# Last graph convolution: all gathers first, all scatters behind them, results kept in the gathered rows

## The diff under test

In layer 5 GpSimd issues all 196 gathers and then all 196 scatters, instead of a scatter eight tiles behind each gather. VectorE writes the result of tile n over the gathered rows of tile n in `state`, and no longer into the ring `out_h`, so its wait for a scattered row of the ring goes. Scatter n reads from `state` and waits, besides the result, for the scatter 14 before it.

```diff
@@ -1222,15 +1221,15 @@
                 def scatter(n):
                     wait_for(pool, out_set, n + 1)
                     pool.indirect_dma_start(self.out[:, :], bass.IndirectOffsetOnAxis(ap=self.end_idx[:, n:n + 1], axis=0),
-                                            out_h[:, n % RING, :], None, bounds_check=NP - 1,
+                                            state[:, n, :], None, bounds_check=NP - 1,
                                             oob_is_err=False).then_inc(scattered[n % RING], 16)
 
-                for n in range(TILES + PUT):
-                    if n < TILES:
-                        gather(n)
-                    if last_layer and n >= PUT:
-                        scatter(n - PUT)
+                for n in range(TILES):
+                    gather(n)
                 if last_layer:
+                    for n in range(TILES):
+                        wait_for(pool, scattered[n % RING], 16 * (n // RING))
+                        scatter(n)
                     for r in range(RING):
                         pool.wait_ge(scattered[r], 16 * TURNS)
 
@@ -1289,11 +1288,9 @@
                         s, r = n % PS, n % RING
                         v.wait_ge(p_done, n + 1)
                         v.wait_ge(res_set, part_of(n) + 1)
-                        if last_layer:
-                            wait_for(v, scattered[r], 16 * (n // RING))
-                        else:
+                        if not last_layer:
                             wait_for(v, out_stored[r // U], 16 * (n // RING))
-                        nc.vector.scalar_tensor_tensor(out=out_h[:, r, :], in0=p_ps[s][:, 0:P], scalar=self.isd_col[:, n:n + 1],
+                        nc.vector.scalar_tensor_tensor(out=state[:, n, :] if last_layer else out_h[:, r, :], in0=p_ps[s][:, 0:P], scalar=self.isd_col[:, n:n + 1],
                                                        in1=res[:, r, :], op0=ALU.mult, op1=ALU.add).then_inc(out_set, 1)
```

More of the change, by code:

```diff
@@ L47 @@
 PART = 4
-PUT = 8
 HALF = TILES // 2
```

## The computation

```python
def _graph_conv(h, edge_fea, src, dst, inv_sqrt_deg, W, b, residual, act):
    m = h[src] + edge_fea
    agg = jax.ops.segment_sum(m, dst, num_segments=h.shape[0])
    rst = agg @ W + b
    rst = rst * inv_sqrt_deg
    if residual:
        rst = rst + h
    if act:
        rst = jax.nn.relu(rst)
    return rst

h = jnp.maximum(_layernorm(x, axis=-1), 0.0)
h = _graph_conv(h, edge_fea, src, dst, inv_sqrt_deg, W0, b0, True, True)
h = _graph_conv(h, edge_fea, src, dst, inv_sqrt_deg, W1, b1, True, True)
h = _graph_conv(h, edge_fea, src, dst, inv_sqrt_deg, W2, b2, False, False)
x = x + h
```

## Baseline

| | before |
|---|---|
| time, median of 3 runs | 2482.4 us (2481.82 to 2486.69) |
| profiled execution, its time | 2480.54 us |
| its span | 2478.8 us |
| GpSimd busy | 1749.8 us, 71% |
| layer 4's gathers | from 1695.1 us |
| layer 5's first gather and last scatter start | 1960.77 us, 2475.52 us |

### Its profile

One profiled execution on the slowest core, in us unless ns is written; L12 is line 12 of the kernel. 1 busy time (PEld: TensorE's weight loads), 2 busy tenths in 40 slices (PEclk: granted clock), 3 DMA queues, 4 the chain that ended last, 5 costly groups with the idle time before them and its releaser, 6 DMA issues. The chain is left out here.

```text
span 2478.8 us, 42810 instructions
## 1 busy us (share of the span) xinstructions
PE 1826.1 (74%) x9807; PEld 1525.2 (62%) x9807; DVE 1784.0 (72%) x6878; ACT 1257.1 (51%) x3557; POOL 1749.8 (71%) x1778
## 2 busy tenths in 40 slices
PE   5978898499999997999999956775666544444443
PEld 4766777278888886888888845554555433333332
DVE  6989999588888886888999957776777533333333
ACT  5989999444444434777777734443444311111110
POOL 7777777777777757777444157776777677777777
PEclk9999999799999998999999977666667655555555
DMA  9999998556666644455655457775555422222221
GB/s 208 255 270 286 337 368 310 208 173 206 204 202 203 202 157 169 165 194 179 212 190 183 158 177 229 228 215 159 172 176 172 137 81 80 82 82 74 82 82 54
DMA packets 293035, 453.76 MB, mean 183 GB/s; under 512 B 49248, under 2 KB 187262, under 8 KB 292788
## 3 DMA queue, kind: packets, MB, share of 16 engines
q1 hardware_dynamic: 227778, 363.33, 45.7%
q0 software_dynamic: 59648, 85.12, 12.3%
q10 hardware_dynamic: 5362, 2.57, 0.5%
HBM read 275.70 MB, written 193.30 MB: 189 GB/s over the span
## 5 line engine op out<-in xcount | busy, mean ns | idle before, releaser
L1276 DVE TENSOR_TENSOR_SCAN c_agg_t<-joins,c_agg_t,c_t_ps 128x128 f32<-128x128 uint8 x585 | 278.2, 476 | 456.2 <-PE c_t_ps L1336 453.3
L1334 PE MATMUL c_t_ps<-ident,state 128*128 128x128 f32 x588 | 245.8, 418 | 461.0 <-DMA state<-h_table,slot_idx 374.3
L1314 ACT ACTIVATE c_shift_ps<-gb,isd_col 128x128 f32<-128x128 f32 x588 | 187.5, 357 | 698.0 <-DVE c_res L1285 695.4
L1218 POOL DMA_INDIRECT state<-h_table,slot_idx x392 | 395.0, 1008 | 140.8 <-issue 104.5
L1334 PEld LDWEIGHTS c_t_ps<-ident,state 128*128 128x128 f32 x588 | 110.0, 187 | 551.7 <-DMA state<-h_table,slot_idx 451.2
L858 PE MATMUL r_y_ps<-w,r_ht_masked 128*128 128x256 f32 x1568 | 374.5, 382 | 19.0 <-DVE r_msg L788 18.9
L1126 PE MATMUL r_y_ps<-w,r_ht_masked 128*128 128x256 f32 x1568 | 372.4, 381 | 0.0
L1343 PE MATMUL c_p_ps<-gw,c_agg_t 128*128 128x128 f32 x1176 | 347.8, 394 | 21.8 <-DVE c_out_h L1296 20.7
L858 PEld LDWEIGHTS r_y_ps<-w,r_ht_masked 128*128 128x128 f32 x1568 | 284.4, 191 | 53.4 <-issue 22.6
L947 POOL DMA_INDIRECT r_src_p<-px_table,state_idx x196 | 198.4, 1012 | 167.9 <-PE r_t_ps L1136 118.2
L1343 PEld LDWEIGHTS c_p_ps<-gw,c_agg_t 128*128 128x128 f32 x1176 | 282.2, 295 | 51.9 <-DVE c_agg_t L1276 31.5
(11 more groups left out here) (136 smaller groups left out, 4273.8 us busy)
## 6 DMA issues: line engine op xcount, KB each, us to landing
px_table<-x_ring SPq DMA_DIRECT2D x98, 512.0 KB, 11.5
c_edge<-in_edge SPq DMA_DIRECT2D x84, 448.0 KB
x_ring<-in_x SPq DMA_DIRECT2D x98, 256.0 KB
result<-res_ring SPq DMA_DIRECT2D x98, 256.0 KB
h_table<-h_ring SPq DMA_DIRECT2D x98, 256.0 KB, 9.3
r_dst_bc<-dst_f SPq DMA_DIRECT2D x56, 448.0 KB, 7.0
r_pair_bc<-pairs SPq DMA_DIRECT2D x56, 448.0 KB
px_table<-r_pair SPq DMA_DIRECT2D x28, 896.0 KB, 4.5
```

The lines of the kernel that those rows point to most:

```text
L1218: pool.indirect_dma_start(state[:, n, :], None, source[:, :], bass.IndirectOffsetOnAxis(ap=idx[:, n:n + 1], axis=0), bounds_check=EP - 1, ...
L1276: nc.vector.tensor_tensor_scan(along(agg_t[:, a, :], n), along(self.joins[:, n * P:(n + 1) * P], n), along(t_ps[s][:, 0:P], n), agg_t[:, p ...
L1314: nc.scalar.activation(shift_ps[:, n % U % PART, :], bias[:, :], ACT.Copy, scale=self.isd_col[:, n:n + 1]).then_inc(shift_set, 1)
L1334: nc.tensor.matmul(t_ps[s][:, 0:P], state[:, n, :], self.ident[:, :], start=True, stop=False, is_transpose=True)
```

## A guess before measuring

GpSimd's serial issuing bounds the last convolution: 196 gathers x 1.30 = 254.8 us from 1960.77, then 195 x 1.275 us to the last scatter at 2464.2, against 2475.52. Saving 11.3 us, it predicted 2471 us, range 2466 to 2479.

## Measured

About level: a run takes 0.45% less time than it did.

| | before | after |
|---|---|---|
| median of 6 runs each | 2484.14 us (2481.82 to 2486.69) | 2473.64 us (2469.53 to 2478.05) |
| ratio, 95% interval | | 0.9955 [0.9942, 0.9969] |
| profiled execution, time and span | 2480.54, 2478.8 us | 2469.92, 2468.2 us |
| layer 5: first gather starts | 1960.77 us | 1961.10 us |
| layer 5: last scatter starts | 2475.52 us | 2464.95 us |

The kernel is faster by 10.5 us by the medians. The two traces put it in one place: layer 5's work on GpSimd is 10.90 us shorter, and its first gather starts 0.33 us later than before.

What follows compares the result with a forecast made beforehand.

Steps and rivals of the forecast that it cites:

- The bound: Last convolution: GpSimd's 392 issues, one after another, set its length; compute is no new limit, gathers alone feeding it at 1.30 us a tile.
- The size: Last convolution: gathers 1.30 us apart, then scatters 1.275 us apart, taking away 11.3 us, nearly all alternation's dearer pace.
- the scatters at the tail of the old kernel: Scatters behind one another there take 0.97 us, 1.275 us from start to start; this pace was used for all new scatters.
- The path behind the last scatter: End of the kernel: its 0.97 us of issue and 2.3 us of landing stay, as results are long ready.
- The way to a smaller gain: Scatters of the last convolution keep 1.31 us; the saving is then 4 us, no change by the prediction's bound.
- The way to slower: Second wait before each scatter costs another 0.10 us of gap for 182 scatters: 18 us, time 2489 us; slower's chance 0.05.
- VectorE's wait for the ring: Last convolution: the wait for a free ring row goes with the change, but lies off the path.

## Looking back

### Why the prediction was right, and what it left out

The main cause, outright: GpSimd's issuing of 196 gathers and 196 scatters sets the length of the last layer, and an issue takes it 0.02 to 0.05 us longer if one of the two issues before it, or both, were of the other direction. The change took away nearly all of the changes of direction, which shortened the layer from 514.75 to 503.85 us, 10.90 of 2479 us. With the new path of the results and the old alternating order the layer took 514.80 us and the kernel 2483.98 us, as before the change (2483.10 us in the runs beside it): the order alone is the cause.

- The bound. GpSimd's issuing was said to bound the layer, and the compute not to, because layer 4 does the same work per tile at 1.30 us. It held: 254.91 us for the 196 gathers of layer 5 (1961.10 to 2216.01), where 254.8 had been worked out.
- The size. The scatters were costed at the 1.275 us of the last ones before the change, 248.6 us from the start of the first to the start of the last; they took 248.94 us. The layer was to be 11.3 us shorter and was 10.90 us shorter; 0.07 us of the difference are the first two scatters, which pay for the change (1.02 and 0.99 us against 0.97). The predicted 2471 us stood against a median of 2473.64 us, inside the range of 2466 to 2479; the kernel before came out at 2484.14 us in the runs beside it, 1.7 us above the 2482.4 us that the prediction started from.
- That the scatters at the tail of the old kernel were a fair sample was a step without proof, since the other engines are nearly idle there as well. It held, and idleness was not why: with seven gathers and seven scatters in turn, the third scatter of a block took 0.97 us while TensorE and VectorE worked and the last 0.97 us while they were idle, and the dearest gathers, 1.04 us, fell where both were idle.
- The path behind the last scatter was said to stay, at 0.97 us of issue and 2.3 us of landing. Its length stayed, 3.28 us from the start of the last scatter to the end of the span before and 3.25 us after. Its parts were misread: the trace counts the landing from the start of the issue, 2.2 us, and the last 1.0 us or so comes behind the landing.
- The way to a smaller gain, scatters that keep 1.31 us, was put at a saving of 4 us; from the rows it comes to 4.5 us. It did not occur: the scatters started 1.28 us apart.
- The way to slower, that the second wait in front of each scatter would widen the gap, did not occur: the gap is 0.30 us with one wait or with two. VectorE's wait for the ring was said to lie off the path, and the old order without that wait was not faster.
- What the prediction left out is how the price of alternation comes about; it took the two paces from the old trace and needed none. An estimate of 0.06 to 0.08 us for every pair of changes gave 505.6 to 506.1 us for blocks of seven; these took 507.34 us, because a change makes two issues dearer, 0.13 us for a pair. Blocks of two, with half the changes of strict alternation, took 516.60 us, no less than alternation's 514.80 us: in strict alternation the issue two before is of the same direction, so an issue pays only for the one just before it, about 0.06 us for a pair.
- What in the change of direction costs is partly settled. A bound that changes at each issue isn't it: with one bound for both the layer took 514.73 us. Nor is it another table, index tile and target at each issue: with a gather in place of every scatter (the layer's results then not stored), still alternating between two kinds of gathers, an issue took 1.00 us and the layer 508.54 us, 391 issues at 1.30 us. What GpSimd does differently for the one direction and the other inside an issue no trace here shows. The Trainium skill, "GPSIMD Engine Reference" (section "4. When to use GPSIMD"), says that a pair of GpSimd's cores writes the descriptors of such a DMA, one those of the read side and the other those of the write side; that the roles of the two in a gather and a scatter differ is a possible ground, and was only argued.

The Trainium skill, "Perfetto Trace Analysis" (section "DMA Instruction — SWDGE (GPSIMD)"), says that the profiled span of such an instruction ends when its descriptors are written, not when the data has landed. The trace agrees: a scatter's issue takes 0.97 us, and its data have landed 2.2 us after the issue starts. That is why the prediction could add up GpSimd's rows and leave the transfers out but for the last.

### What to carry to other kernels

Where one engine issues all indirect DMAs and its row shows only issues and one constant gap (here 0.30 us), the layer costs the number of issues times length plus gap, and what counts is what shortens an issue or drops one; here the other engines' work was pressed into half the time without effect on the end. If gathers and scatters share that engine, compare their durations in alternation with those of a stretch of one direction, which the same trace may have at its start or tail, as here, and group them in long runs if memory holds the results: blocks of seven gave two thirds of the gain in the layer (7.4 of 10.9 us), blocks of two none (516.60 us against 514.75). A gap that is labelled with a releaser is no wait if it is as long as the gaps labelled "issue".

### What the runs showed of the hardware that was not expected

- The length of an indirect DMA's issue on GpSimd depends on what it issued before, up to two issues back: in blocks a gather took 1.04, 1.02, then 1.00 us behind scatters, a scatter 1.02, 0.99, then 0.97 us behind gathers.
- In strict alternation an issue (1.02 to 1.03 us for a gather, 1.00 us for a scatter) is cheaper than just behind a block of seven or two (1.04 and 1.02 us). The prices of the issue before and of the one two before simply add up: 0.02 and 0.02 us for a gather, 0.03 and 0.02 us for a scatter.
- In the gather phase TensorE was busier than before in the same layer, 68.83 of 100 us at a granted clock of 0.64 of full speed, a mix of its two levels (1.2 and 2.4 GHz), against 42.39 us at 0.50, the lower level, with the new path of the results in alternating order, where 152 matmuls fell into 100 us in place of 308; as it waits for gathers in both, neither changes the end.
